# Cross-attention and quantised FFN on one core: shifted scores from a second product, and the floor of the exponentials split over VectorE and GpSimd

### What is the reference?

```python
def xattn(query, key_value, ...):        # query: layernorm(x), 32 x 128 x 256; key_value: 32 x 128 x 192
    q, k, v = ...                        # projections with bias, 16 heads of D = 16
    attn = einsum('bhqd,bhkd->bhqk', q, k) * D ** -0.5
    attn = softmax(clip(attn, -1e4, 1e4), axis=-1)
    return einsum('bhqk,bhkd->bqhd', attn, v).reshape(B, Nq, 256) @ Wo + bo
x = x + xattn(layernorm(x), ctx, ...)
x = x + ffn(layernorm(x), ...)           # activations and weights fake-quantised to 8 bits, silu(gate) * up, 704 hidden
```

### What was edited?

The shifted scores are no longer made by subtraction and transposition. Keys and queries get spare rows: a second product of them yields the scores less the row maximum directly with the keys on partitions. For it the clamped maxima are written into a spread tile, turned by two 128x128 transposes, and added by VectorE to copies of the query rows (`qa`); GpSimd adds constants in spare rows to the keys (`ka`). The maxima are clamped at `LOW - CLAMP`, and the exponentials get a floor of exp(-60): strips 0 and 1 on GpSimd, strips 2 and 3 on VectorE. The pipeline is one batch deeper: the first scores of batch b+1 are made in step b, `pT` has two buffers, and the banks have new tenants. GpSimd normalises in one operation instead of two. The hardware loop over batches 20 to 25 is unrolled, loads of weights are issued later, and the end of the phase is reordered accordingly.

```diff
-FIRST, LAST = 20, 25
+LOW = 60.0
+FLOOR = math.exp(-LOW)
...
         TENANTS = {
-            "A": [("XT", 2, "act_xt", 1, 1), ("PV", -1, "dve_o", 1, 1)],
-            "B": [("T2", -1, "act_neg", 4, 3), ("Q", 1, "act_q", 1, 1), ("WO", -2, "dve_x1", 1, 1)],
-            "C": [("T3", -1, "act_neg", 4, 4), ("V", 0, "act_v", 1, 1), ("T0", 0, "act_neg", 4, 1)],
-            "D": [("K", 1, "act_km", 2, 2), ("T1", 0, "act_neg", 4, 2)],
+            "A": [("T0", 0, "act_neg", 4, 1), ("PV", -1, "dve_o", 1, 1)],
+            "B": [("T1", 0, "act_neg", 4, 2), ("K", 2, "act_km", 2, 2)],
+            "C": [("T2", 0, "act_neg", 4, 3), ("Q", 2, "act_q", 1, 1)],
+            "D": [("T3", 0, "act_neg", 4, 4), ("V", 1, "act_v", 1, 1)],
         }
+        BANK_M, BANK_XT, BANK_WO, BANK_SPARE = [ps_s[:, k, :] for k in range(4)]
...
-            def turn_scores(b, m, w, name, at):
...
-                for j in range(4):
-                    mm = eng.transpose(bank[:, j * P:(j + 1) * P], sp[:, w, j * P:(j + 1) * P], ident[:, :])
-                mm.then_inc(s["pe_t"], 1)
+            def turn_shifts(b):
...
+                wait(eng, s["dve_m"], b.count())
+                for e in range(2):
+                    at = (P + 16) * e
+                    mm = eng.transpose(BANK_M[:, e * P:(e + 1) * P], shifts[:, at:at + P], ident[:, :])
+                mm.then_inc(s["pe_m"], 1)
+            def shifted_scores(b):
...
+                wait(eng, s["pool_ka"], b.count())
+                wait(eng, s["dve_qa"], b.count())
...
+                for w, bank in enumerate("ABCD"):
+                    tenant(b, f"T{w}", bank)
+                for c in range(KC):
+                    for e in range(2):
+                        for w, bank in enumerate(STRIPS):
+                            rows, j = slice(32 * w, 32 * w + 32), 2 * c + e
+                            mm = eng.matmul(bank[:, j * P:(j + 1) * P], ka[b.par][rows, c, e, :], qa[rows, c, e, :],
+                                            start=True, stop=True)
+                mm.then_inc(s["pe_st"], 1)
...
             def step(b):
-                scores(b)
-                turn_scores(b, b - 1, 2, "T2", "B")
-                turn_scores(b, b - 1, 3, "T3", "C")
+                turn_shifts(b)
+                project_out(b - 3)
+                turn_rows(b)
+                shifted_scores(b)
+                scores(b + 1)
+                weigh(b)
                 project_keys(b)
                 project_queries(b)
                 project_values(b)
-                turn_rows(b)
-                project_out(b)
-                weigh(b)
-                turn_scores(b, b, 0, "T0", "C")
-                turn_scores(b, b, 1, "T1", "D")
...
+            def spare_keys(n):
+                wait(eng, s["act_km"], n.count(2, 2))
+                wait(eng, s["pe_st"], (n - 2).count())
+                row = spare_row[:, :, :].rearrange("p c (e o) -> p c e o", o=1).broadcast_to([P, KC, 2, S])
+                eng.tensor_tensor(ka[n.par][:, :, :, :], km[n.par][:, :, :, :], row, ALU.add).then_inc(s["pool_ka"], 1)
+            def clip(b):
+                if b.there():
+                    tiles = pT[b.par][:, 0:2, :]
+                    wait(eng, s["act_exp"], b.count(2, 1))
+                    eng.tensor_scalar(tiles, tiles, FLOOR, None, ALU.max).then_inc(s["pool_clip"], 1)
...
-                    eng.tensor_tensor(xh[n.par][:, :], xh[n.par][:, :], rstd1[:, 0:1].broadcast_to([P, C]), ALU.mult) \
-                       .then_inc(s["xh_done"], 1)
+                    eng.tensor_scalar(xh[n.par][:, :], X[:, n.c, :], mv1[n.par][:, 0:1], rstd1[:, 0:1],
+                                      ALU.subtract, ALU.mult).then_inc(s["xh_done"], 1)
...
-            def shift(b, half):
...
-                    eng.scalar_tensor_tensor(
-                        out=sp[:, ws, :].rearrange("p w (j t) -> p (w j) t", j=4),
-                        in0=ps_s[:, ws, :].rearrange("p w (j t) -> p (w j) t", j=4),
-                        scalar=-CLAMP, in1=m, op0=ALU.max, op1=ALU.subtract).then_inc(s["dve_sub"], 1)
+            def shifted_rows(b):
...
+                    wait(eng, s["pe_m"], b.count())
+                    wait(eng, s["pe_st"], (b - 1).count())
...
+                    for e in range(2):
+                        shift = BANK_M[:, e * P:(e + 1) * P].rearrange("p (o t) -> p o t", o=1).broadcast_to([P, KC, P])
+                        rows = eng.scalar_tensor_tensor(out=qa[:, :, e, :], in0=qT[b.par][:, :, :],
+                                                        scalar=own_rows[:, e:e + 1], in1=shift,
+                                                        op0=ALU.mult, op1=ALU.add)
+                    rows.then_inc(s["dve_qa"], 1)
+            def clip(b, half):
+                if b.there():
+                    wait(eng, s["act_exp"], b.count(2, half + 1))
+                    tiles = pT[b.par][:, 2 * half:2 * half + 2, :]
+                    eng.tensor_scalar(tiles, tiles, FLOOR, None, ALU.max).then_inc(s["dve_clip"], 1)
...
                 clamp_max(b)
...
-                turn_back(b - 2)
-                shift(b, 0)
-                shift(b, 1)
+                turn_heads(b - 2)
+                shifted_rows(b)
...
+                clips(b - 1)
+                turn_back(b - 2)
```

More of the change, by code:

```diff
@@ L10 @@
+import math
 from contextlib import ExitStack
@@ L88, in wait, with batch_steps @@
         eng.wait_ge(sem, value)
[L91 to L99, removed]
+def batch_steps(step):
+    for b in range(BEGIN, END):
         step(Ix(b))
@@ L194, in xattn_ffn @@
             km = [sba(f"km{k}", [P, KC, 2, S]) for k in range(2)]
+            ka = [sba(f"ka{k}", [P, KC, 2, S]) for k in range(2)]
+            qa = sba("qa", [P, KC, 2, S])
+            shifts = sba("shifts", [P, 2 * P + 16])
             vaug = [sba(f"vaug{k}", [P, H, 32]) for k in range(2)]
             mx = sba("mx", [P, 4, 4])
-            mc = sba("mc", [P, 4, 4])
-            sp = sba("sp", [P, 4, 512])
-            pT = sba("pT", [P, 4, 512])
+            pT = [sba(f"pT{k}", [P, 4, 512]) for k in range(2)]
             o32 = sba("o32", [P, H, 32])
@@ L265, in turned @@
         def turned(n):
-            bank, emptied, count = ((ps_s[:, 2, :], "dve_sub", 2 * B), (ps_s[:, 3, :], "dve_sub", 2 * B),
-                                    (BANK_D[:, :], "act_neg", 4 * LATE + 2), (ps_s[:, 1, :], "dve_neg", 1),
-                                    (ps_s[:, 2, :], "act_wT", 1), (ps_s[:, 3, :], "act_wT", 2))[n]
+            bank, emptied, count = ((BANK_XT, "dve_max", B), (BANK_SPARE, "dve_max", B),
+                                    (BANK_C[:, :], "dve_neg", 2), (BANK_D[:, :], "dve_neg", 2),
+                                    (BANK_M, "dve_o", B - 1), (BANK_SPARE, "act_wT", 2))[n]
             return bank.bitcast(BF16), emptied, count
[L274 to L280, removed]
+        early = (LATE - 1) % 2
+        late_o = ka[early][:, :, :, :].rearrange("p c e t -> p (c e t)").rearrange("p (h r) -> p h r", h=H)
+        late_attn = km[early][:, 0, :, :].rearrange("p e t -> p (e t)").rearrange("p (h d) -> p h d", h=H)
+        late_attnT = km[early][:, 1, :, :]
         late_rc = mx[:, :, :].rearrange("p w j -> p (w j)")
-        MAXIMA = {1 + k: (k // 6, k % 6) for k in range(18)}
+        MAXIMA = {0: [(0, m) for m in range(6)], 1: [(1, 0), (1, 1)], 2: [(1, 2)], 3: [(1, 3)], 4: [(1, 4)], 5: [(1, 5)]}
+        MAXIMA.update({8 + m: [(2, m)] for m in range(6)})
         SCALED = {7: (0, 0), 8: (0, 3), 13: (1, 0), 14: (1, 3), 19: (2, 0), 26: (2, 3)}
         ROUNDED = {9: 0, 15: 1, 27: 2}
+        STRIPS = [bank[:, :] for bank in ps_g]
         GP = [(1, 3, 4)] * (NG - 1) + [(1, 3)]
@@ L355, in step @@
                     load_ctx(b + 2)
+                if b.i is None and b.c == 0:
+                    gate_or_up_load(eng, w_up, wu_f, "wu_in")
+                if b.i is None and b.c == 1:
+                    load_wo()
+                if b.i is None and b.c == 2:
+                    down_load(eng)
             load_x(Ix(0))
@@ L360, in _ @@
             load_ctx(Ix(1))
-            load_x(Ix(2))
+            for b in (2, 3, 4):
+                load_x(Ix(b))
             gate_or_up_load(eng, w_gate, wg_f, "wg_in")
[L363 to L366, removed]
             load_x(Ix(5))
-            down_load(eng)
-            batch_steps(eng, step)
+            batch_steps(step)
             for g in range(NG):
@@ L483, in scores @@
                 wait(eng, s["act_q"], b.count())
-                wait(eng, s["dve_sub"], (b - 1).count(2, 2))
+                wait(eng, s["dve_qa"], (b - 1).count())
+                if (b + 1).there() and (b.i is not None or b.c > 0):
+                    wait(eng, s["act_xt"], (b + 1).count())
+                if (b - 4).there():
+                    wait(eng, s["dve_x1"], (b - 4).count())
                 for c in range(KC):
@@ L508, in weigh, with weigh_tiles @@
                 wait(eng, s["act_v"], m.count())
```

(206 more changed lines are left out.)

188 lines of the change are left out of this document (75 added, 113 removed).

### What does the profiler show before the change?

The page is one execution under the profiler, slowest core; times in us unless marked ns, Lnnn a source line. Parts: engine busy times, 40 slices in busy tenths (PEclk is TensorE's granted clock), DMA queues, the critical chain, the costliest instruction groups (busy, mean ns, idle before and its releaser), DMA issues.

```text
span 364.6 us, 9816 instructions
## 1 busy us (share of the span) xinstructions
PE 345.1 (95%) x3409; PEld 257.0 (70%) x3415; DVE 332.3 (91%) x597; ACT 279.9 (77%) x528; POOL 195.4 (54%) x354
## 2 busy tenths in 40 slices
PE   6899999999999999999999999999978999987995
PEld 4678888878887887887888888888744434343553
DVE  2689999999999999999999999999985899998997
ACT  3488876898778977888876778776687999948980
POOL 4633666665566665555666665563241656730341
PEclk9999999999999999999999999999999999998999
DMA  7911011110001110000011100000000000000444
GB/s 217 294 45 29 28 31 33 40 29 27 27 27 33 36 41 25 27 28 27 28 32 31 37 11 14 13 13 13 1 3 0 2 0 2 0 1 3 144 146 173
DMA packets 19750, 15.57 MB, mean 43 GB/s; under 512 B 2426, under 2 KB 19452, under 8 KB 19708
## 3 DMA queue, kind: packets, MB, share of 16 engines
q1 hardware_dynamic: 18704, 14.16, 12.6%
q10 hardware_dynamic: 1004, 0.86, 0.8%
HBM read 10.82 MB, written 4.19 MB: 41 GB/s over the span
## 4 chain that ended last, share of the span: by engine, by line
PE 42%; DVE 35%; issue 9%; ACT 8%; DMA 3%; POOL 1%; DVEq 1%; SPq 0%; POOLq 0%; ACTq 0%
DVE mx L1013 12%; PE ps_g L500 8%; DVE sp L1028 7%; PE ps_s L488 4%; PE ps_g L518 4%; PE ps_g L475 4%; PE ps_g L442 3%; DVE o L1080 3%; ACT Hb L870 3%; DMA X<-in_x 3%; PE ps_g L704 2%; PE ps_s L704 2%; PE ps_g L643 2%; DVE X L1130 2%; DVE stats L1140 2%
## 5 line engine op out<-in xcount | busy, mean ns | idle before, releaser
L727 ACT ACTIVATE pT<-ps_g 128x512 f32<-128x512 f32 x124 | 67.3, 594 | 47.5 <-PE ps_g L500 47.4
L1013 DVE TENSOR_REDUCE mx<-ps_s 128x16 f32<-128x2048 f32 x32 | 73.2, 2287 | 5.0 <-PE ps_s L488 3.4
L1028 DVE SCALAR_TENSOR_TENSOR sp<-ps_s,mc 128x1024 f32<-128x1024 f32 x64 | 74.2, 1198 | 0.1
L500 PE MATMUL ps_g<-consts_sb,sp 128*128 128x128 f32 x496 | 67.7, 279 | 1.1 <-DVE sp L1028 1.1
L733 ACT ACTIVATE pT<-pT 128x1024 f32<-128x1024 f32 x62 | 65.6, 1058 | 1.9
L500 PEld LDWEIGHTS ps_g<-consts_sb,sp 128*128 128x128 f32 x496 | 53.3, 141 | 17.4 <-issue 17.0
L931 POOL TENSOR_TENSOR vareps<-mv,eps_sb 128x1 f32<-128x1 f32 x32 | 6.1, 190 | 73.6 <-DVE mv L1105 73.6
L997 POOL TENSOR_TENSOR Hb<-Hb,upc 128x512 f32<-128x512 f32 x23 | 29.0, 1274 | 23.3 <-ACT upc L876 14.5
L488 PE MATMUL ps_s<-km,qT 32*128 32x256 f32 x512 | 36.7, 400 | 0.1
L475 PE MATMUL ps_g<-wo,attnT 128*128 128x256 f32 x124 | 33.0, 389 | 1.4 <-DVE attnT L1089 1.1
L518 PE MATMUL ps_g<-pT,vaug 128*32 128x128 f32 x992 | 33.7, 276 | 0.6 <-ACT xhT L783 0.6
(11 more groups left out here) (188 smaller groups left out, 737.1 us busy)
## 6 DMA issues: line engine op xcount, KB each, us to landing
X<-in_x SPq DMA_DIRECT2D x32, 128.0 KB, 2.3
out<-y SPq DMA_DIRECT2D x15, 256.0 KB, 2.2
ctx<-in_ctxT SPq DMA_DIRECT2D x32, 64.0 KB, 1.8
ctx<-in_ctxT SPq DMA_DIRECT2D x32, 32.0 KB, 2.0
wd_f<-in_w_down SPq DMA_DIRECT2D x1, 704.0 KB, 4.2
wg_f<-in_w_gate SPq DMA_DIRECT2D x1, 640.0 KB, 5.3
wu_f<-in_w_up SPq DMA_DIRECT2D x1, 640.0 KB, 5.9
wq<-in_Wq ACTq DMA_DIRECT2D x1, 256.0 KB, 4.0
```

Source lines behind the costliest of these rows:

```text
L500: mm = eng.transpose(bank[:, j * P:(j + 1) * P], sp[:, w, j * P:(j + 1) * P], ident[:, :])
L727: eng.activation(pT[:, w, :], bank[:, :], ACT.Relu, scale=-1.0).then_inc(s["act_neg"], 1)
L1013: eng.tensor_reduce(mx[:, :, :], ps_s[:, :, :].rearrange("p w (j t) -> p w j t", j=4), AX.X, ALU.max).then_inc(s["dve_max"], 1)
L1028: eng.scalar_tensor_tensor(out=sp[:, ws, :].rearrange("p w (j t) -> p (w j) t", j=4), in0=ps_s[:, ws, :].rearrange("p w (j t) -> p (w j) t ...
```

### What were the times without the change?

| | before |
|---|---|
| median of three runs | 367.04 us |
| profiled execution, its time | 366.41 us |
| profiled execution, its span | 364.6 us |
| TensorE busy (PE) | 345.1 us, 95% |
| VectorE busy (DVE) | 332.3 us, 91% |
| ScalarE busy (ACT) | 279.9 us, 77% |
| GpSimd busy (POOL) | 195.4 us, 54% |
| mean granted TensorE clock | 0.995 |

### Faster or slower?

The kernel now needs 8.1% more time.

The kernel became slower: 398.21 us (median of four runs, 396.32 to 398.36) against 367.11 us before (366.81 to 371.01). The ratio is 1.081, with a 95% interval from 1.0745 to 1.088. The profiled execution took 396.32 us, with a span of 394.5 us.

What follows compares the result with a forecast made beforehand. TensorE was taken to set the attention phase's pace, falling from 7.88 to about 7.55 us a batch; 0.33 us over 31 batches saves about 10 us, drain and unrolling cancel, giving 357 us (347 to 367).

Steps and rivals of the forecast that it cites:

- the load put on GpSimd: Attention phase, GpSimd's work per batch after the change: 6.3 to 7.8 us, lower half expected, beside about 7.55 us for TensorE.
- The floor: GpSimd's floor on 1024 elements per batch: about 1.05 us at the fill's rate, over 2.5 us at the two-input rate.
- Fusing each normalisation: GpSimd in the attention phase: fusing its normalisations was to save two passes a batch.
- the rival: Way to slower: GpSimd's floor at two-input rate, held up by VectorE's floor; about 8.1 us a batch, 374 us; slower 0.18.
- The addition to the keys: New GpSimd addition of 128x512 per batch, taken at 1.27 us by its product rows.
- TensorE's saving: TensorE per batch, 7.88 to about 7.55 us: transposes about 1.9 us out; score round 1.4, transposes 0.23, waiting 0.1 in.
- VectorE falls off the path: VectorE per batch: loses 2.4 us of shifts, gains two row operations and a floor, falls to about 7 us.
- The drain: End of the attention phase: the deeper pipeline's longer drain was allowed 0.5 us back.
- the unrolled loop: Where the loop is unrolled, a gain as large as the drain's allowance, 0.5 us.

### Why was the prediction wrong?

The forecast was 357 us (347 to 367) and faster. The measured time is 398.2 us.

The main cause is that GpSimd became the engine that sets the pace of the attention phase. After the change it works without a gap through 9.23 us a batch, where TensorE's 7.9 us set the pace before. The largest new piece is the floor under two strips, 2.77 us a batch. With that floor alone left out the kernel took 353.5 us, so it costs 44.7 us. With the floor moved to VectorE the kernel took 362.8 us, 1% faster than before. GpSimd's whole load counts, and not only the floor: with the floor kept and its addition of the output bias, 0.72 us, left out, a steady batch fell by 0.71 us, and the kernel took 380.9 us.

**The step that failed** is the load put on GpSimd: "6.3 to 7.8 us, and I expect the lower half", beside 7.55 us for TensorE. The upper end of that sum already lay above TensorE's, and only the rate of a fill spoke for the lower half. Three of its terms were mis-sized:

- The floor was taken at 1.05 us, by the rate of a fill, with 2.5 us as the other bound. It took 2.77 us.
- Fusing each normalisation from two operations into one was to save two passes a batch. A fused operation takes 1.23 us, and the two that it replaces took 0.61 us each. It saved nothing, about 1.2 us a batch less than assumed.
- Time lost to VectorE was in the rival alone. It is 0.45 us a batch: with VectorE's clamp left out, GpSimd's batch fell from 9.23 to 8.78 us as the two engines' operations no longer met there: the one-element `rstd` took 0.57 us in place of 1.01.

The addition to the keys was over-sized the other way, 1.27 against a measured 1.03 us. With these four put right, 6.3 us becomes 9.4 us; a batch took 9.23 us, as the spans of GpSimd's rows overlap by some hundredths each. The forecast's way to slower (the floor at the rate of two inputs and held up by VectorE, GpSimd at 8.1 us a batch, 374 us) named the right mechanism and was given a chance of 0.18. It had the floor's size nearly right and the fusion wrong, and what was held up was not the floor, which took 2.77 to 2.78 us each time, but `rstd`.

**TensorE's saving was right in kind and too small.** The forecast took TensorE from 7.88 to 7.55 us a batch, with 1.4 us for the second score round. The round took 0.96 us. Without GpSimd's floor a steady batch takes 7.24 us, with TensorE busy 97% of the time, so the gain was larger than forecast, and hidden behind GpSimd.

**VectorE falls off the path only in part.** The forecast gave it "about 7 us" and allowed nothing for its clamp of 16 elements. From 60 us to the last batches the clamp takes 0.39 us on average even without GpSimd's floor, against 0.175 us before the change, and 1.89 us with it. In a batch of the kernel after VectorE is busy 9.02 of 9.20 us and looks as full as GpSimd. But 2.26 us of that are the clamp, and it is not the main cause: with the clamp left out the kernel still took 390.4 us, GpSimd still had no gap, and VectorE waited for it. With all of the floor on VectorE it works through 7.70 us a batch with hardly a gap, and sets the pace.

**The drain** was allowed 0.5 us more and took 3.3 us more (20.9 against 17.6 us). It is 20.9 us without GpSimd's floor as well (239.22 to 260.15), so that floor is not what lengthens it. Whether the deeper pipeline or the reordered end of the phase does was not tested, and neither was the 0.5 us that the unrolled loop was to give.

The Trainium skill bears on the floor: the page GPSIMD Engine Reference, section 3.1, gives 769 ns for 512 elements as the best case of a tight loop. The floor did not come near that best case: 128x512 took 1.50 us, and 128x1024 took 2.77 us.

### What carries over to other kernels?

Before work goes to an engine that looks half idle, add up that engine's batch from measured rows, with the new operations at the slowest rate that a near relative shows, and compare the sum with the pace of the pipeline, not with the engine's share of the span. Here that sum, as made before the change, reached 7.8 us a batch beside TensorE's 7.55 us, which was warning enough. 54% busy left room for the addition of 128x512 to the keys, but not for a floor besides: with a floor of 128x512 in place of 128x1024 the kernel still took 373.6 us. Fusing two operations saved nothing on GpSimd (1.23 us for the fused one, 0.61 us for each of the two); look for a row of the fused form before counting on it. To prove that an engine is full, take away an operation on it that nothing urgent waits for: if a steady batch falls by that operation's length, it is.

### What did the runs show of the hardware?

- GpSimd's one-input floor costs (2.77 - 1.50) / 512 = 2.5 ns an element, no less than its two-input product (1.27 us for 512 elements), and at 128x512 it takes longer than the two-input addition to the keys (1.50 against 1.03 us). VectorE floors 1024 elements in 0.68 us and 2048 in 1.22 us.
- VectorE's `tensor_scalar` between SBUF tiles and GpSimd's operations lengthen each other where they meet: the clamp took 0.18 us at best and 2.26 us in the steady rhythm of the kernel after; GpSimd's one-element addition took 0.18 us, and 0.89 us beside VectorE's floor. The Trainium skill, SBUF — State Buffer, section "Who interferes with whom", says that `tensor_scalar` can take the port pair that VectorE shares with GpSimd, and that the second to issue blocks until the first instruction has finished. The traces agree on the first and not always on the second. With the clamp left out, VectorE's floor ran from 212.26 for 0.94 us, wholly inside GpSimd's floor of 2.78 us from 211.62. And in the kernel after, the clamp lasted beyond the end of two GpSimd operations and finished inside the third:

```profile
206.81 2.26 DVE L1036 TENSOR_SCALAR shifts<-mx 128x16 f32<-128x16 f32 x1
208.98 0.17 DVE L1159 BATCH_NORM_AGGREGATE mv<-stats 128x2 f32<-128x6 f32 x1
```

GpSimd's bias addition ended at about 207.0, its addition to the keys at 208.0, and its floor began at 208.01. What lets VectorE in was not settled, and the profile's spans on GpSimd are rough.
- TensorE products with 32 rows cost about the same for the same columns in this case: sixteen products of 128 columns with twice the weight loads held the engine 0.96 us, eight of 256 columns 1.01 us.
